# Streaming copies of the columns in the products of an LSTM recurrence, and identity products in slots with few columns

### Which function is being tuned?

```python
def step(carry, xp_t):                 # _L1_cond_ref: 512 steps, one after the other
    prev_h, prev_c = carry
    h_bar = xp_t + prev_h @ Wh         # Wh is 256 x 1024
    i = sigmoid(h_bar[:, 0:H]); f = sigmoid(h_bar[:, H:2*H]); o = sigmoid(h_bar[:, 2*H:3*H])
    g = tanh(h_bar[:, 3*H:4*H])
    next_c = f * prev_c + i * g
    next_h = o * tanh(next_c)
    return (next_h, next_c), next_h
...
x = x + L0_ffn(L0_cond(x));  x = x + L1_ffn(L1_cond(x))     # mixtures of experts
x = x + L2_ffn(L2_cond(x));  x = x + L3_ffn(L3_cond(x))
```

### What does the change do?

In each step a `low` product streams its column of h 16 times (16 columns), and a `high` product its two columns 16 times (32 columns), into columns of the bank that nobody reads; the last `high` product of a bank stays at two. An identity product streams its 6, 6 or 4 columns 16 times (96, 96, 64). After the filler products of a slot, `idle` adds identity products into LGA, each of up to 384 columns, as many columns as the slot's f16 fillers lack of 1024, and no more than its f16 and (fourfold) f32 columns lack of 1120. They wait until ScalarE has read LGA in this step.

```diff
+COPIES = 16
+FILL, FILL_TIME = 1024, 1120
+
+def streamed(part, items):
+    ...
+    return sum(half.get(x[0], 0) for x in items), 4 * sum(full.get(x[0], 0) for x in items)
+
+def idle_columns(half, full):
+
+    left = max(0, min(FILL - half, FILL_TIME - half - full)) // 32 * 32
+    return [min(384, left - at) for at in range(0, left, 384)]
...
+                def wide(bank, k, c, w, copies):
+
+                    dst = bank[:, :].rearrange("p (j w) -> p j w", w=16)[:, 0:copies, 2 * k:2 * k + w]
+                    return dst, h[:, 2 * c:2 * c + w].unsqueeze(1).to_broadcast([P, copies, w])
+
                 def low(bank, at, m, c):
                     for k in range(m):
-                        ins = PE.matmul(bank[:, 2 * k:2 * k + 1], wh(WL, c, at + k), h[:, 2 * c:2 * c + 1], start=False, stop=False)
+                        if True:
+                            dst, src = wide(bank, k, c, 1, COPIES)
+                        else:
+                            dst, src = bank[:, 2 * k:2 * k + 1], h[:, 2 * c:2 * c + 1]
+                        ins = PE.matmul(dst, wh(WL, c, at + k), src, start=False, stop=False)
                     return ins
 
                 def high(bank, at, m, c):
                     for k in range(m):
-                        ins = PE.matmul(bank[:, 2 * k:2 * k + 2], wh(WH, c, at + k), h[:, 2 * c:2 * c + 2],
-                                        start=False, stop=c == C - 1 and k == m - 1)
+                        last = c == C - 1 and k == m - 1
+                        if True and not last:
+                            dst, src = wide(bank, k, c, 2, COPIES)
+                        else:
+                            dst, src = bank[:, 2 * k:2 * k + 2], h[:, 2 * c:2 * c + 2]
+                        ins = PE.matmul(dst, wh(WH, c, at + k), src, start=False, stop=last)
                     return ins
...
-                    PE.matmul(bank[:, 0:2 * m], IDH[:, :], inputs, start=True, stop=False)
+                    dst = bank[:, 0:2 * m]
+                    if True:
+                        dst = bank[:, 0:16 * COPIES].rearrange("p (j w) -> p j w", w=16)[:, :, 0:2 * m]
+                        inputs = inputs.unsqueeze(1).to_broadcast([P, COPIES, 2 * m])
+                    PE.matmul(dst, IDH[:, :], inputs, start=True, stop=False)
...
+            def idle(t, columns):
+
+                if columns:
+                    pe.wait_ge(l_gate[0], t + 1)
+                for w in columns:
+                    PE.matmul(LGA[:, 0:w], IDH[:, :], WH[:, OFF["Wh_ifo"]:OFF["Wh_ifo"] + w], start=True, stop=True)
+
...
+                    if part[0] == "chunk" and part[1] < NQ - 1:
+                        idle(slot.t - 1, idle_columns(*streamed(part, items)))
...
+                half, full = streamed(("tile", tile[0]), PLAN["tile", tile[0]][tile[1]]) if tile else (0, 0)
+                full += sum({"row": 4 * 4, "mat": 4 * 512, "misc": 64}.get(kind, 0) for kind, _ in others)
+                idle(slot.t - 1, idle_columns(half, full))
```

More of the change, by code:

```diff
@@ L331, in since @@
     return step_of(q0, "down", e0) + 1 if half else step_of(q0, "up", (e0 + 1) * UP - 1) + QUARTERS
+COPIES = 16
+FILL, FILL_TIME = 1024, 1120
+def streamed(part, items):
+    n = P if part[0] == "tile" else OWN[part[1]]
+    half = {"up": n, "down": n, "z2": n, "mid": n, "y0T": n, "y3T": n, "gate1": 2 * n, "h0": 2 * D, "out0": D, "exp2": D,
+            "hid3": D, "shared": D, "outs": D, "out3": D, "xp": 6 * 96, "xq": 6 * 32}
+    full = {"uT": 2 * n, "xT": 2 * P, "x1T": 2 * P, "xnT": 2 * P, "x3T": 2 * P, "rT": 2 * P, "sum1T": 2 * P, "nT": 2 * P,
+            "h0T": 2 * P, "bias1": 2 * n, "g1T": n, "g2T": n, "g3T": 2 * n, "g0T": n, "bias2": D, "bias3": D, "biaso": D}
+    return sum(half.get(x[0], 0) for x in items), 4 * sum(full.get(x[0], 0) for x in items)
+def idle_columns(half, full):
+    left = max(0, min(FILL - half, FILL_TIME - half - full)) // 32 * 32
+    return [min(384, left - at) for at in range(0, left, 384)]
 class Slots:
```

### Where does the old version spend its time?

The page is one execution under the profiler, slowest core; times in us unless marked ns, Lnnn a source line. Parts: engine busy times, 40 slices in busy tenths (PEclk is TensorE's granted clock), DMA queues, the critical chain, the costliest instruction groups (busy, mean ns, idle before and its releaser), DMA issues.

```text
span 1155.2 us, 56472 instructions; the slowest of 8 cores (1146.0 to 1155.2 us)
## 1 busy us (share of the span) xinstructions
PE 1051.1 (91%) x22273; PEld 950.4 (82%) x22273; DVE 877.9 (76%) x6977; ACT 578.8 (50%) x3226; POOL 22.2 (2%) x41
## 2 busy tenths in 40 slices
PE   7599999999998999899999999998999999988876
PEld 2388887888888887789999998987899998877764
DVE  1688888888888888887777777778877777777455
ACT  1354555565555555655555553433556653434640
POOL 1001000000000200000000000000000000000000
PEclk9555555555555555555555555555555555555887
DMA  8402354554365653434734344102045655213910
GB/s 270 153 3 71 96 174 137 169 168 141 124 187 175 186 178 109 131 111 130 201 96 132 104 122 113 57 21 76 3 138 174 182 172 157 76 39 94 268 48 3
DMA packets 100854, 144.15 MB, mean 125 GB/s; under 512 B 7746, under 2 KB 72930, under 8 KB 100589
## 3 DMA queue, kind: packets, MB, share of 16 engines
q1 hardware_dynamic: 100109, 139.64, 40.0%
q0 software_dynamic: 480, 0.92, 0.3%
HBM read 114.58 MB, written 25.43 MB: 121 GB/s over the span
## 4 chain that ended last, share of the span: by engine, by line
PE 67%; DVE 13%; issue 10%; ACT 7%; DMA 1%; SPq 1%; DVEq 1%; POOL 0%; POOLq 0%
PE DP L1615 12%; PE LGA L1544 9%; PE LGA L1549 8%; PE AP L1615 6%; PE LGB L1549 6%; PE LGB L1544 6%; PE AP L1513 4%; PE LGO L1549 4%; PE LGO L1544 4%; DVE H L1025 4%; ACT TC L770 3%; DVE LGO L1012 3%; ACT TOG L767 2%; DMA EW<-in_resident 1%; DVE H L1028 1%
## 5 line engine op out<-in xcount | busy, mean ns | idle before, releaser
L765 ACT ACTIVATE TG<-LGA 128x3 f32<-128x3 f32 x512 | 88.4, 173 | 439.1 <-DVE LGA L1012 438.6
L1544 PE MATMUL LGA<-H,WL 128*128 128x1 f16 x3072 | 199.3, 167 | 27.1 <-DVE H L1025 10.7
L1025 DVE SCALAR_TENSOR_TENSOR H<-TOG,TC 128x1 f16<-128x1 f32 x1024 | 144.3, 163 | 79.8 <-ACT TC L770 29.4
L1544 PEld LDWEIGHTS LGA<-H,WL 128*128 128x128 f16 x3072 | 160.9, 105 | 46.2 <-DVE H L1025 39.4
L1544 PE MATMUL LGB<-H,WL 128*128 128x1 f16 x3072 | 193.9, 165 | 0.0
L770 ACT ACTIVATE TC<-DC 128x1 f32<-128x1 f32 x1024 | 164.3, 201 | 6.2
L1549 PE MATMUL LGA<-H,WH 128*128 128x2 f16 x3072 | 160.2, 167 | 2.4 <-issue 1.2
L1544 PEld LDWEIGHTS LGB<-H,WL 128*128 128x128 f16 x3072 | 161.1, 104 | 0.0
L1549 PE MATMUL LGB<-H,WH 128*128 128x2 f16 x3072 | 153.1, 165 | 1.3 <-issue 1.3
L1017 DVE SCALAR_TENSOR_TENSOR WORK<-TG 128x2 f32<-128x2 f32 x1024 | 139.1, 158 | 6.3
L1012 DVE TENSOR_REDUCE LGA<-LGA 128x3 f32<-128x6 f32 x512 | 86.5, 169 | 56.6 <-PE LGA L1549 47.4
(11 more groups left out here) (307 smaller groups left out, 2654.6 us busy)
## 6 DMA issues: line engine op xcount, KB each, us to landing
EW<-split_weights SPq DMA_DIRECT2D x244, 256.0 KB, 4.1
EW<-in_stream SPq DMA_DIRECT2D x48, 512.0 KB, 4.3
split_weights<-EW SPq DMA_DIRECT2D x48, 512.0 KB, 5.6
EW<-in_factors SPq DMA_DIRECT2D x32, 256.0 KB, 4.8
EW<-in_factors SPq DMA_DIRECT2D x8, 512.0 KB, 12.7
EW<-in_resident SPq DMA_DIRECT2D x7, 512.0 KB, 13.6
XP<-split_weights SPq DMA_DIRECT2D x8, 256.0 KB, 6.4
EW<-in_tmpw SPq DMA_DIRECT2D x6, 256.0 KB, 8.0
```

What stands on the lines that cost most here:

```text
L765: A_.activation(TG[:, 4 * c:4 * c + 3], (LGA, LGB)[c][:, 8:11], ACT.Tanh, scale=1.0 / 128).then_inc(l_gate[c], 1)
L1025: V.scalar_tensor_tensor(h16[:, c, 0:1], TOG[:, c:c + 1], 1.0, TC[:, c:c + 1], ALU.add, ALU.mult).then_inc(l_hi[c], 1)
L1544: ins = PE.matmul(bank[:, 2 * k:2 * k + 1], wh(WL, c, at + k), h[:, 2 * c:2 * c + 1], start=False, stop=False)
```

### How long did it take before?

| | before |
|---|---|
| median of 3 runs | 1156.24 us (1156.19 to 1157.81) |
| the profiled execution: its time, its span | 1157.03 us, 1155.2 us |
| PE, PEld busy | 1051.1 us (91%), 950.4 us (82%) |
| DVE busy | 877.9 us (76%) |
| ACT busy | 578.8 us (50%) |
| granted TensorE clock, mean of each core | 0.536 to 0.542 of 2.4 GHz |
| chain of waits | PE 67%, DVE 13%, issue 10%, ACT 7% |

### What did the forecast say?

The prediction took TensorE, nearly tied with VectorE, as the limit, with VectorE setting the pace once the clock rose. It took 30 us of reduction waits and about 5 us off: 1156 - 35 = 1121 us, range 1090 to 1185 us.

### Did it help?

The edit cost 2.7% of the run time.

| | before | after |
|---|---|---|
| median | 1157.01 us (4 runs, 1156.19 to 1157.81) | 1187.61 us (4 runs, 1186.36 to 1192.1) |
| ratio, 95% interval | | 1.0272 (1.025 to 1.0293) |
| the profile's span | 1155.2 us | 1189.1 us |
| granted clock, mean of each core | 0.536 to 0.542 | 0.914 to 0.924 |

The page of the kernel after: busy time, the granted clock in 40 slices, the chain of waits, and two groups (line, engine, operation, tiles, shapes, count, then busy us, mean ns, idle us before them with what ended most of it). L1614 are the filling products, those that `idle` adds.

What follows compares the result with a forecast made beforehand.

Steps and rivals of the forecast that it cites:

- the clock would rise: Where the change acts, TensorE's granted clock was to rise from 0.50; the gain depended on it, chance 7 in 10.
- fillers would then take half: At the higher clock the filler products, eight of 115 columns at 0.80 us, would halve, about 0.4 us less of a step.
- copies in the recurrence's products cost next to nothing: Most added columns hide under weight loads: six products at 0.16 us are 27 ns each, about what 32 columns take.
- The identity products grow from 6 to 96 columns: In each recurrence step, at a clock staying 0.50, the three identity products take about 0.21 us instead of 0.07.
- The filling products had a price only for a clock that stays low: If the clock stays at 0.50, they and the identity products' 0.14 us in some 280 later steps add 40 to 60 us.
- VectorE then sets the pace: little changes in the opening's 230 steps: With TensorE faster, VectorE limits the opening, where LGA's reduction starts as the 0.58 us filler ends; little gain there.
- Some 0.2 us: In a step without a filler, an estimated 0.2 us stays between VectorE's last operation and the next reduction.
- the 30 us counted after the opening: Outside the opening, 30 us of the 56.6 us that LGA's 512 reductions wait were counted as gain.
- The 5 us from the products that fillers wait for and the start of the last window's work: A further gain of about 5 us, from products that fillers wait for and the start of the last window's work.
- It is granted 0.97 only after the recurrence: Before the change, TensorE's clock was read as 0.50 until the recurrence ends, then 0.97, busy 71% with wide products.
- The side on which the time ended: Slower by over 0.2%, chance 0.26; strongest way there: clock stays at 0.50, added columns cost 40 to 60 us, about 1206 us.

### Why was the prediction wrong: the identity products were priced at the fillers' rate, and the filling at nothing?

The main cause of the 2.7%: in the opening's 159 steps with 512 to 1024 columns of filling products (those that `idle` adds) TensorE's loop came to 2.01 us (median), over the 1.86 us that these steps took before, at VectorE's pace. The identity products take 0.43 us a step in place of 0.06 to 0.08 us and the filling another 0.46 us, more together than the doubled clock gives back there. These steps lost 30.5 us. With the opening left as it was and the change made from step 230 on, the kernel took 1156.57 us, as fast as before (ratio 0.999, 0.9956 to 1.0023).

With the identity products' copies taken from zeros that lie side by side (called zero copies below) and three narrow identity products for the real input, all else the same, the kernel took 1164.76 us in place of 1187.61 us, and the median of these steps went back to 1.88 us. On the slowest cores 10 us of this came in the opening and 12.5 us in the later steps. All eight cores show what it changed in the opening: at a clock of 0.95 or more these steps lost 22 to 24 us a core with the change, and at most 5.3 us with zero copies. The steps at lower clocks lost 5 to 10 us with the change and 5 to 17 us with zero copies, which kept the kernel over its time before.

Point by point:

- That the clock would rise, given 7 chances in 10, was right: 0.54 to 0.92 as a mean, 0.97 from 200 to 400 us.
- That fillers would then take half was right: eight of 115 columns took 0.41 us in place of 0.80.
- That copies in the recurrence's products cost next to nothing was right: six products take 0.14 to 0.19 us in place of 0.16, with 32 columns in place of 2. That it is the weight loads that hide them was not tested by itself. They gain nothing from the clock either: with the copies six take 0.14 to 0.16 us at 0.50 as well.
- The step that failed: "The identity products grow from 6 to 96 columns" had them priced at the rate of the fillers, 0.21 us for the three at the low clock and so about half that at the high one. They took 0.43 us at 1.00 and 0.45 us at 0.50: about 1.7 ns for each column (0.16 us / 96), where 115 columns of a filler take 0.05 us. Their source is the cause: the same columns into the same targets from zeros side by side took 0.04 to 0.06 us. It isn't that values are repeated: the recurrence's products repeat two neighbouring columns of h 16 times, and 32 such columns take 25 ns, under 0.8 ns each. What is left is the distance: the f16 values of XP for one step lie 512 values, 1 KB, apart. The Trainium skill's page "Advanced Engine Details and Errata", section "SBUF Cachelines", says that SBUF is read in lines of 16 bytes, and that reads which each hit another line are slowed. The traces agree that such reads are slow here, 0.16 against 0.04 to 0.06 us; at what distance it begins no run shows.
- The filling products had a price only for a clock that stays low. At the high clock 1024 columns take 0.43 to 0.46 us, and they can start only when ScalarE has read LGA. In a step with few fillers there is little for the clock to halve: it gave 0.40 us back on four f32 products, and 0.46 + 0.35 us was added.
- "VectorE then sets the pace: little changes in the opening's 230 steps" held for VectorE's pace and not for the kernel. With zero copies the median of the 159 steps is 1.88 us at a high clock against 1.86 us at the low one before, so the clock had nothing to give there. But the step left out that TensorE, 90% busy in these steps before, could become the longer loop again.
- "Some 0.2 us" between VectorE's last operation and the next reduction in a step without a filler was too little: the timeline shows 0.32 us, as the six products wait for h's low part (with zero copies it is written at 600.75 us, the six start at 600.80 and the reduction at 601.15). So the 208 later steps without filling columns came from a median of 1.91 to 1.83 us only, and of the 30 us counted after the opening 10 came with zero copies and none with the change's own.
- The 5 us from the products that fillers wait for and the start of the last window's work did not come: from the last step to the end it is 96.7 us against 95.5.
- "It is granted 0.97 only after the recurrence" was misread: before, the clock was at 1.00 in the first 31 us too, with TensorE busy for 21 of them. Nothing in the sum hangs on it.

The side on which the time ended had been named, but for another reason: it was to be slower if the clock stayed low. So its argument did not foresee this outcome.

What stays open: with the change, 12 of the 159 steps ran at lower clocks and took 2.58 us on average, 8 of the 30.5 us. Before some of these falls TensorE ran f32 products. With zero copies in all 512 steps 18 such steps of the slowest core cost 17 us, and the kernel is still 0.66% over its time before. There TensorE stood idle eight times in the opening, 11.1 us together, with nothing in the profile to wait for (1.78 us the longest), and seven of the eight falls came in or soon after such a time (1.27 us from 236.38 us on, and the clock fell at 240.1); with the change and before, no core has an idle time of this kind in the opening. What makes them is not shown, and no run took them or the f32 products away. Filling that doesn't wait for LGA's read was not tried either.

### What carries over to other kernels?

Before columns are added to hold a clock, price them by a row with the same source layout: a broadcast of values 1 KB apart took 1.7 ns a column here at either clock, some four times the 0.4 ns that columns side by side took at the high one. Then ask in each stage which engine's loop is the longer: where VectorE sets the pace, a faster TensorE gives nothing and every added product can only lengthen the other loop; the change made only where fillers are dense, with copies from values side by side, took 0.6% off (ratio 0.9938, 0.9908 to 0.9968).

### What did the runs show of the hardware?

The time of the identity products with copies from XP is the same at both clock levels (0.43 us at 1.00, 0.45 us at 0.50), while the filling's columns, which lie side by side, go with the clock. This chain of waits of the kernel after, at a granted clock of 0.50 (164.4 to 167.5 us), has both:

```profile
164.65 0.85 PE AP L1533 x4
165.50 0.88 PE LGA L1614 x3
166.38 0.14 PE LGA L1594
166.52 0.16 PE LGB L1594
166.68 0.11 PE LGO L1594
...
167.25 0.16 PE LGB L1583 x6
```

The filling takes 0.88 us here in place of 0.46 at 1.00, the identity products 0.41 us, as elsewhere.

Products with few columns do not follow the clock: six of 32 columns took 0.15 us at the high level, 25 ns each, and 0.16 us at the low one (the last line above), 27 ns each, as six of 2 columns did before. The Trainium skill's page "TensorE: Matmul & The Clock Gate", section "Wait — 56ns, not 53.3ns?", says that starts of matmuls come no closer than about 25 ns however few the columns. The trace agrees with its 25 ns.
